# Transposing the first eight row tiles of h inside the last block of layer 1 of a two-layer graph attention kernel

## What was changed

The last of the 8 blocks of layer 1 is written out behind the hardware loop instead of running in it. In it, after the matmuls of group 5 for k = 1, the four tiles of chunk 0 are transposed into columns 260 to 387 of banks 0 to 3, and after those for k = 3 the four of chunk 1 into the same columns of banks 4 to 7. They are ordinary matmuls of h with the identity matrix as the moving operand, where the kernel before used the transpose instruction with the same operands. ScalarE copies both chunks after its last signs of that block and ahead of its evacuation of the sums. In group 6, TensorE waits for the copy of chunk 0 before k = 0 and for that of chunk 1 before k = 2. The two transposes and copies behind the block are gone; the wait for all banks stays.

```diff
-        def tensor_core(pe, L, within=lambda g: None):
+        def tensor_core(pe, L, within=lambda g: None, last_block=lambda g: lambda k, begin: None):
             for g in range(NG):
                 tensor_unit(pe, L, 0, g, True)
                 within(g)
-            with pe.Fori(1, NB) as b:
+            with pe.Fori(1, NB - 1) as b:
                 for g in range(NG):
                     tensor_unit(pe, L, b, g, False)
+            for g in range(NG):
+                tensor_unit(pe, L, NB - 1, g, False, last_block(g))
...
             def factored0():
 
                 run_core(act, first0, lambda b, g: scalar_unit(act, b, g), [], [], (), others0)
+                for c in range(2):
+                    act.wait_ge(trans_mm, c + 1)
+                    nc.scalar.activation(featT[:, c * IB:(c + 1) * IB].rearrange("p (b i) -> p b i", b=KT),
+                                         banks[:, 4 * c:4 * c + 4, SPARE:SPARE + P], ACT.Copy,
+                                         accum_out=hsum[:, c:c + 1]).then_inc(hT_ready, 1)
                 for k in range(KT):
                     scalar_evac(act, L0, NB - 1, k, k == KT - 1)
...
-            features_copy(0)
-            features_copy(1)
             for c in range(NB - 3):
                 values_copy(c)
                 features_copy(c + 2)
...
-                tensor_core(pe, L0, vsum_rest)
-
-                pe.wait_ge(L0["banks_free"], T - KT + 1)
-                transposed(0)
-                transposed(1)
+                def last_block(g):
+
+                    def around(k, begin):
+
+                        if g == NG - 3 and not begin and k % 2 == 1:
+                            c = k // 2
+                            pe.wait_ge(L0["ln1"]["h_done"], c + 1)
+                            for j in range(KT):
+                                mm = nc.tensor.matmul(bank[4 * c + j][:, SPARE:SPARE + P], h[:, KT * c + j, :], ident[:, :],
+                                                      start=False, stop=False, skip_group_check=True)
+                            mm.then_inc(trans_mm, 1)
+                        if g == NG - 2 and begin and k % 2 == 0:
+                            pe.wait_ge(hT_ready, k // 2 + 1)
+
+                    return around
+
+                tensor_core(pe, L0, vsum_rest, last_block)
                 pe.wait_ge(L0["banks_free"], T)
```

More of the change, by code:

```diff
@@ L450, in tensor_core1, with tensor_unit @@
                     tensor_unit1(pe, 2 * NW - 1, 1, g, False, range(4 * half, 4 * half + 4))
-        def tensor_unit(pe, L, b, g, first):
+        def tensor_unit(pe, L, b, g, first, around=lambda k, begin: None):
             v = xy5(L)
@@ L462, in tensor_unit @@
                     pe.sem_inc(L["pe_begun"], 1)
+                around(k, True)
                 for j in range(G):
@@ L471, in tensor_unit @@
                     mm.then_inc(L["tiles_done"], 1)
+                around(k, False)
             if g < NG - 1:
                 mm.then_inc(L["mask_used"], 1)
-        def tensor_core(pe, L, within=lambda g: None):
+        def tensor_core(pe, L, within=lambda g: None, last_block=lambda g: lambda k, begin: None):
             for g in range(NG):
@@ L1229, in others0, with features_copy @@
                 act.wait_ge(fbc_dve, 3)
+            def features_copy(c):
+                act.wait_ge(trans_mm, c + 1)
+                nc.scalar.activation(featT[:, c * IB:(c + 1) * IB], bank[c % 2][:, :], ACT.Copy,
+                                     accum_out=hsum[:, c:c + 1]).then_inc(hT_ready, 1)
             def factored0():
                 run_core(act, first0, lambda b, g: scalar_unit(act, b, g), [], [], (), others0)
+                for c in range(2):
+                    act.wait_ge(trans_mm, c + 1)
+                    nc.scalar.activation(featT[:, c * IB:(c + 1) * IB].rearrange("p (b i) -> p b i", b=KT),
+                                         banks[:, 4 * c:4 * c + 4, SPARE:SPARE + P], ACT.Copy,
+                                         accum_out=hsum[:, c:c + 1]).then_inc(hT_ready, 1)
                 for k in range(KT):
@@ L1240, in general0 @@
                 general_scalar(act, L0)
+                features_copy(0)
+                features_copy(1)
             branch(act, L0, factored0, general0)
[L1244 to L1248, removed]
             def values_copy(c):
```

## What the kernel has to compute

```python
h = jnp.maximum(_layernorm(x, axis=-1), 0.0)          # x: 4096 x 128
x = x + _L0_gnn_ref(h, inlayer2, adj, W, b, w1, b1, w2, b2)
h = jnp.maximum(_layernorm(x, axis=-1), 0.0)          # the h of the second layer
x = x + _L1_gnn_ref(h, adj, W1, b1, W2, b2, W3, b3, a)
# _L1_gnn_ref, two heads of 64:
W1h = (h @ W1.T + b1).reshape(n, HEADS, C)            # W2h, W3h in the same way
s1 = jnp.einsum('nhc,hc->nh', W1h, a1)                # s2 from W2h
e = jax.nn.leaky_relu(s1[:, None, :] + s2[None, :, :], ALPHA)
e = jnp.where(adj[:, :, None] == 1, e, NEG)
att = jax.nn.softmax(e, axis=1)
h_prime = jnp.einsum('ijh,jhc->ihc', att, W3h)
```

## The kernel as it stood

| what | value |
| --- | --- |
| time, median of three runs | 554.85 us |
| the profiled execution's own time | 554.42 us |
| its span | 552.6 us |
| TensorE busy | 523.2 us (95%) |
| VectorE busy | 493.5 us (89%) |
| ScalarE busy | 436.4 us (79%) |
| share of TensorE in the chain that ended last | 80% |
| matmuls of layer 1, L468 | 2048 |

### One profiled run, no edit

The page is one execution under the profiler, slowest core; times in us unless marked ns, Lnnn a source line. Parts: engine busy times, 40 slices in busy tenths (PEclk is TensorE's granted clock), DMA queues, the critical chain, the costliest instruction groups (busy, mean ns, idle before and its releaser), DMA issues.

```text
span 552.6 us, 16181 instructions
## 1 busy us (share of the span) xinstructions
PE 523.2 (95%) x6489; PEld 478.0 (86%) x6489; DVE 493.5 (89%) x899; ACT 436.4 (79%) x631; POOL 22.7 (4%) x28
## 2 busy tenths in 40 slices
PE   5769999999999999999986999999999999999995
PEld 4448888888888888888874998999999999999995
DVE  4799999999999898989489989999999979899793
ACT  0769997685959494948179999999898979799760
POOL 1300001010101001010110000000000000000000
PEclk9889999999999999999997999999999999999998
DMA  8998589998999999997415553644555464836010
GB/s 274 301 356 280 184 307 403 351 380 300 408 353 399 338 397 321 402 337 299 171 42 167 192 180 117 191 155 121 186 154 171 140 210 126 250 105 207 7 40 21
DMA packets 73439, 129.09 MB, mean 234 GB/s; under 512 B 6632, under 2 KB 14504, under 8 KB 73384
## 3 DMA queue, kind: packets, MB, share of 16 engines
q1 hardware_dynamic: 68648, 125.95, 66.1%
q10 hardware_dynamic: 4736, 2.36, 1.6%
HBM read 109.38 MB, written 18.91 MB: 232 GB/s over the span
## 4 chain that ended last, share of the span: by engine, by line
PE 80%; ACT 7%; DVE 6%; issue 3%; DMA 2%; POOL 1%; SPq 0%; DVEq 0%; ACTq 0%; POOLq 0%
PE banks L436 41%; PE banks L468 36%; ACT sign L272 3%; DMA b<-in_b 1%; ACT vals L1185 1%; ACT xy L870 1%; DVE mask L413 1%; DMA edge<-f_rows 1%; PE banks L1691 1%; DVE edge L355 1%; DVE mask L417 1%; PE banks L430 1%; PE banks L1622 1%; POOL rstd L696 1%; ACT sign L305 1%
## 5 line engine op out<-in xcount | busy, mean ns | idle before, releaser
L436 PE MATMUL banks<-xy,mask 128*128 128x130 f16 x4096 | 245.2, 220 | 2.7 <-DVE mask L417 2.6
L436 PEld LDWEIGHTS banks<-xy,mask 128*128 128x128 fp8e4 x4096 | 242.3, 97 | 3.3 <-issue 1.9
L468 PE MATMUL banks<-xy,mask 128*128 128x258 f16 x2048 | 232.4, 274 | 4.7 <-DVE mask L373 4.3
L468 PEld LDWEIGHTS banks<-xy,mask 128*128 128x128 fp8e4 x2048 | 200.1, 98 | 36.1 <-issue 5.3
L305 ACT ACTIVATE sign<-edge,nfc 128x1024 int8<-128x1024 f32 x202 | 213.2, 1137 | 0.6 <-DMA edge<-f_rows 0.6
L272 ACT ACTIVATE sign<-f1bc,nfc 128x512 int8 (+1 forms) x256 | 160.6, 719 | 0.2 <-issue 0.2
L355 DVE TENSOR_SCALAR edge<-raw 128x2048 uint8<-128x2048 int32 x64 | 77.9, 1219 | 0.2 <-issue 0.2
L499 ACT ACTIVATE tb<-banks,uvcur 128x258 f32<-128x258 f32 x32 | 15.1, 473 | 58.4 <-PE banks L468 58.4
L365 DVE SCALAR_TENSOR_TENSOR mask<-edge,sign 128x512 int32<-128x512 int32 x64 | 43.5, 680 | 1.9 <-ACT sign L272 0.8
L373 DVE SCALAR_TENSOR_TENSOR mask<-edge,mask 128x512 int32<-128x512 int32 x64 | 43.7, 683 | 0.1
L413 DVE SCALAR_TENSOR_TENSOR mask<-f1bc,sign 128x1024 int32<-128x1024 int32 x32 | 39.0, 1219 | 1.1 <-PE banks L436 1.1
(11 more groups left out here) (154 smaller groups left out, 284.2 us busy)
## 6 DMA issues: line engine op xcount, KB each, us to landing
raw<-in_adjT SPq DMA_DIRECT2D x64, 1024.0 KB, 7.9
codes<-edge SPq DMA_DIRECT2D x64, 256.0 KB, 8.0
f1bc<-codes SPq DMA_DIRECT2D x32, 512.0 KB, 3.5
featT<-codes SPq DMA_DIRECT2D x32, 512.0 KB, 3.7
edge<-f_rows SPq DMA_DIRECT2D x8, 512.0 KB, 4.6
x<-in_x ACTq DMA_DIRECT2D x4, 512.0 KB, 11.2
featT<-in_inlayer2T SPq DMA_DIRECT2D x4, 512.0 KB, 8.2
result<-x SPq DMA_DIRECT2D x3, 512.0 KB, 5.3
```

The costliest lines, as they stand in the source:

```text
L436: mm = nc.tensor.matmul(bank[k][:, 130 * kind:130 * kind + 130], mask1(g, kind)[:, c], v[:, G * g + j, hh, kind, :, :], start=False, stop= ...
L468: mm = nc.tensor.matmul(sums(L, k, 0)[kind], mask_of(L, g, kind, 0)[:, c], v[:, t, 0, kind, :, :], start=begin, stop=end)
```

## Timing with the edit

Run time stayed within half a per cent, up by 0.41%.

The changed kernel takes 556.89 us (median of 20 runs) against 555.19 us before (median of 20). The ratio of the runs is 1.0041, with a 95% interval of 1.0029 to 1.0053: 1.6 to 2.9 us slower, 2.3 us in the middle. The two medians themselves lie 1.70 us apart.

What follows compares the result with a forecast made beforehand. TensorE was taken to set the time, with no gap in the last block: +1.75 + 0.1 - 0.24 - 0.2 = +1.4 us, so 556.25 us, predicted as 556.2 us, range 554.6 to 557.5.

Steps and rivals of the forecast that it cites:

- The cost of the matmuls, 1.75 us: In layer 1's last block, eight added f32 matmuls of 128 columns lengthen TensorE's path by 1.75 us, all inside the block.
- The strongest counter case: Added matmuls fit slack that the block's dense rows hide; only the shorter gap and the loop show, giving 554.3 us.
- 0.1 us for new waits and changes of type: On TensorE's path in the last block, the new waits and changes of type add 0.1 us.
- 0.24 us off the gap between block and first projection: Of 1.50 us between block and first projection, 1.26 us remain because of VectorE's last evacuation; 0.24 us are won.
- 0.2 us for one turn of the loop less: Writing layer 1's last block outside the hardware loop may spare TensorE a jump, saving 0.2 us.
- That TensorE is dense again behind the gap: Behind the gap, projections and transposes run back to back on TensorE, so the whole stage moves with its start.

## Looking back

### Why the prediction was nearly right, and what it missed

The forecast was 556.2 us, 1.4 us slower, with 0.52 on no change beyond 0.3% and 0.42 on slower. The change is 2.3 us slower (ratio 1.0041, 1.0029 to 1.0053), or 1.7 us by the medians; the measured 556.89 us lies in the range, but the size was low, and by the ratio the likelier class was the wrong one, though the interval begins just inside 0.3%. The misses do not cancel. Two small savings that were counted on did not come, and a pause that the sum did not have came on top, so the traces have 2.56 us at the end where 1.4 was forecast; the time lies in the range because the range was wide, up to 557.5 us.

The main cause of the outcome is the eight f32 matmuls put into a block in which TensorE has no gap: 0.89 us for each group of four, 1.79 us in all, and the first projection of the second layer starts 1.81 us later, counted from a mark that both traces share (the start of the last unbroken stretch of layer 1's matmuls). With the same eight as transpose instructions, 0.44 us a group, that start came 0.92 us sooner. The second cause is a pause of TensorE behind the second projection, worth 0.84 us at the transpose that sends the rows to DRAM. Ahead of the first projection TensorE jumps over the code for general inputs, which these inputs do not use. With only that jump moved ahead of the wait for the banks, the pause vanished, and that transpose came 1.15 us sooner.

**The cost of the matmuls, 1.75 us: right.** It was worked out from f32 projections of 132 columns, 0.90 us for four. A matmul in f32 against the identity took 0.223 us for 128 columns, while an f16 matmul of 258 columns took 0.112 us: four times as much a column. The Trainium skill, "FP8 and Floating Point Precision", section TensorE Precision Notes, has "True FP32: 4 passes through PE array"; by this the trace agrees in time, although it shows two records a matmul. The transpose instruction, which the kernel before used for the same work, took half of it, 0.11 us. So the move did not only carry 0.88 us of transposes into the dense block, it doubled them.

**The strongest counter case, that slack in the block hides the added matmuls: it did not come.** (Its 554.3 us should read 554.4, from 554.85 - 0.24 - 0.2; and the stretch of 262 to 269 us that was read for it covers groups 4 and 5 of the block, counted from 0, not 5 and 6.) TensorE is busy in all 7.00 of 7.00 us of that stretch, and the 0.90 us that transpose instructions took out of the block came off the start of the projections in full, 0.92 us.

**0.1 us for new waits and changes of type: not there.** The two copies found ScalarE idle, and the matmuls that wait for them kept 0.112 us each.

**0.24 us off the gap between block and first projection: this step failed.** The gap stayed at 1.5 us. The reasoning, that the projection would follow VectorE's last evacuation by 0.15 us, left out the jump between that wait and the projection: in the changed kernel it came 0.42 us behind the evacuation (277.60 to 278.02). With the jump ahead of the wait it came 0.14 us behind (281.01 to 281.15), and the gap was 1.27 us, near the 1.26 forecast. In the kernel before the projection came 0.39 us behind the evacuation and 0.22 us behind ScalarE's copy; which of the two held it is not shown, but without the copies the gap was no shorter.

**0.2 us for one turn of the loop less: this step failed.** With the last block written out and nothing else changed, the first projection came 0.02 us later, and the time was 0.9997 of the kernel before (0.9977 to 1.0016).

**That TensorE is dense again behind the gap: this step failed, and was the largest miss.** The chain of the changed kernel has 0.62 us of "issue" between the second projection and the next transposes, and their start-up adds 0.22 us. It is a wait for instructions, not for data. Shown: with 32 matmuls more in a branch that is jumped over, TensorE stood 3.72 us after its data was there, and the kernel took 561.88 us; with the jump taken early the pause was gone; and with 8 matmul records fewer in the block the pause came 8 records later. The queue that brings instructions moved one packet in 278 to 279 us of the changed kernel, behind the jump:

```profile
DMA packets 1, 0.02 MB, mean 16 GB/s; under 512 B 0, under 2 KB 0, under 8 KB 0
## 3 DMA queue, kind: packets, MB, share of 16 engines
q8 instruction: 1, 0.02, 6.5%
```

It lay between 278.73 and 279.77, and TensorE went on at 281.15. In the kernel with the early jump the packet began at 278.80, 1.1 us before the last matmul of the block ended (279.88). A packet alone makes no pause: the kernel before has one too, from 277.95 to 279.21. The Trainium skill, "Runtime: NRT & Kernel Launch", section Instruction fetch mechanics, says that code is fetched in blocks of 16 KiB ahead of its use, and that a taken branch to code outside what has been fetched stalls until it is there; by that the trace agrees, with 0.62 and 3.72 us. It also says that crossing a block is mostly hidden; here, so soon behind a jump, it was not.

The four terms as measured: +1.79 (matmuls, forecast 1.75), 0 (waits, 0.1), +0.03 (gap, -0.24), +0.02 (loop, -0.2), and +0.84 that the sum did not have. The kernel with the jump taken early, in which neither the jump nor the pause costs, is 1.50 us behind the kernel before at the transpose of the rows and 1.15 us at the end, on either side of the forecast's 1.4.

**What the change could have brought.** With each of the first three projections waiting only for its own banks, the gap closed to nothing, yet the end came no sooner than with the 1.27 us gap (478.30 and 478.31 us from the mark): TensorE then waited 1.0 us for VectorE's h of the last block. The kernel before waits 0.3 us for it already. And VectorE's work on the last block begins when TensorE ends it, which the added matmuls delay.

**What stays open.** It is open why the kernel before and the one with the block only written out have no pause, though they jump behind the same wait. The records fit one account, which is not shown: TensorE goes on 1.4 us after the packet has ended in the changed kernel (279.77 to 281.15); the same 1.4 us in the kernel before puts the next code there at about 280.6 us, an estimate, when TensorE had done some 27 matmul records behind the jump, and the pause would come only where the fetched code ends sooner or about there. In the changed kernel it ended after 20 records, with transpose instructions in the block after 28. Where it ends in the kernel before was not read from the program. Of each pause there is one trace; that it recurs in the changed kernel is borne out by the ratio, 2.3 us against 1.8 for the matmuls alone, but its interval (1.6 to 2.9) does not show it by itself, and the medians are only 1.7 us apart. The times of the kernels with the jump taken early, the wait per bank and the transpose instructions do not separate from the changed kernel's either; what tells them apart is the distances in the traces.

### What to carry to other kernels

Work moved into a stage in which the engine is dense is not hidden; here it was paid there in full, 1.79 us of matmuls for 1.81 us of delay; ask first whether that engine has idle time, and whether the stage left behind was bound by it at all. Check that the moved instruction is still the same kind: a transpose as a plain f32 matmul cost 0.223 us here, the transpose instruction 0.110. And take a jump before a long wait rather than behind it, so that the code behind it arrives while the engine waits: here the rows came 1.15 us sooner by it, in one trace, with a ratio of 1.0018 to the kernel before instead of 1.0041.

### What the hardware showed that was not expected

Code that is never executed made the changed kernel 5.0 us slower (561.88 against 556.89 us): 32 matmuls in a skipped branch put 3.72 us of standstill behind the jump, and in that standstill, 4.86 us without a matmul in all, the granted clock halved (0.50 from 280.0 to 286.8 us), so that the first projection behind it took 2.13 us instead of 1.17. A pause of 1.5 us in the same place, in the changed kernel, left the clock at 1.00.
